# A fused state-space block on eight cores: prologue reordered, the first two units' dt and u spread by TensorE, the first chunk's loads issued one pair at a time

## The edit

The prologue's steps are done in another order and in halves:

- The pixel norms of the first layer are computed four columns at a time, each half ahead of the similarities that need it; three of the four numberings of the nearest word go from VectorE to GpSimd.
- The layer norm's scaling is split between VectorE (channels 0 to 127) and GpSimd (128 to 255). VectorE writes chunk 0's part straight into xs, in halves; before, it went through xn and a DMA.
- Silu, exp, ln and the steps of dt and u work on halves; z of chunk 0, with its silu, moves behind the start of the units.
- For units 0 and 1 TensorE spreads dt and u with a matrix of ones and zeros (`quarters`) into PSUM. ScalarE reads dt there for the decays and copies u to uq.
- The loads: chunk 1's xs goes first, then C's first group and the quarters 2 and 3 of dt and u, with a wait for the landing of dt 2 before the pair 3 and for the landing of u 2 before the quarters 0 and 1 of dt, which units 4 and 5 need; chunk 2's xs and C's second group come behind the landing of u 3.

```diff
+FIRST_UNITS = 2
-PE_FIRST = (["a_group0", "set_words", "a_norm0", "a_norm1"] + [f"a_sim{i}{k}" for i in range(4) for k in range(2)]
+PE_FIRST = (["a_group0", "set_words"]
+            + [n for h in range(2) for n in [f"set_norm{h}"] + [f"a_sim{i}{k}" for i in (2 * h, 2 * h + 1) for k in range(2)]]
             + ["set_dtw", "set_pb", "a_index0", "a_index1", "a_word00", "a_word10", "a_word01", "a_word11", "a_group1"]
-            + ["a_" + w for w in STATS] + ["prep_xc0", "prep_xc1", "prep_raw0", "prep_raw1", "prep_bc", "prep_z"])
+            + ["a_" + w for w in STATS] + ["prep_xc0", "prep_xc1", "prep_raw0", "prep_raw1", "prep_bc"])
...
 # SyncE
-            await_(su_mem, 2)
-            load_chunk(0, 0, "pro", -1)
-            store_c(0, 0)
-            store_dt(0, 0)
-            store_u(0, 0)
-            load_dt(0, 0)
-            load_u(0, 0)
+            load_chunk(1, 0, "pro", -1)
+            for h in range(2):
+                for full, src, kept, done in ((dt_copied, dt, dt_s, s_dtst), (u_full, u, u_s, s_ust)):
+                    await_(full, h + 1)
+                    if h == 0:
+                        sp.dma_start(kept[0, :, 0:HALF], src[:, 0:HALF]).then_inc(done, 16)
+                    else:
+                        sp.dma_start(kept[0, TURN:P, HALF:L], src[0:TURN, HALF:L]).then_inc(done, 16)
+                        sp.dma_start(kept[0, 0:TURN, HALF:L], src[TURN:P, HALF:L]).then_inc(done, 16)
+                if h == 0:
+                    store_c(0, 0)
             load_c(0, 0)
-            for q in range(1, NQ):
+            load_dt(0, 2)
+            load_u(0, 2)
+            await_(s_dtq[2], 16)
+            load_dt(0, 3)
+            load_u(0, 3)
+            await_(s_uq[2], 16)
+            for q in range(FIRST_UNITS):
                 load_dt(0, q)
-                load_u(0, q)
+            await_(s_uq[3], 16)
+            load_chunk(2, 0, "pro", -1)
             load_c(0, 1)
-            for c in range(1, 3):
-                load_chunk(c, 0, "pro", -1)
...
 # GpSimd
-            for name in ("a_mom0", "a_newton0", "a_mom1", "a_newton1", "a_scale0"):
+            for name in ("a_mom0", "a_newton0", "a_which0", "a_which1", "a_which2", "a_mom1", "a_newton1",
+                         "a_scale0", "a_scale1"):
...
 # ScalarE
             act.preload_act_table_set("silu_and_others")
-            for name in ("a_xn0", "a_xn1"):
-                do(name, "pro", -1, 0)
-            act.wait_ge(su_done, 1)
-            for name in ("prep_silu_x", "prep_raw0", "prep_raw1"):
+            do("set_silu0", "pro", -1, NC - 1)
+            do("a_xn0", "pro", -1, 0)
+            do("set_silu1", "pro", -1, NC - 1)
+            act.preload_act_table_set("natural_log_exp_and_others")
+            for name in ("prep_raw0", "set_exp0", "set_ln0", "prep_raw1", "set_exp1", "set_ln1", "prep_bc0", "prep_bc1"):
                 do(name, "pro", -1, NC - 1)
-            act.preload_act_table_set("natural_log_exp_and_others")
-            for name in ("prep_dt_exp", "prep_dt_ln", "prep_bc0", "prep_bc1"):
-                do(name, "pro", -1, NC - 1)
-
-            act.preload_act_table_set("silu_and_others")
-            do("prep_silu_z", "pro", -1, NC - 1)
-            act.preload_act_table_set("natural_log_exp_and_others")
+            do("a_xn1", "pro", -1, 0)
             for g in range(AHEAD):
                 decay(0, 0, g)
+                if g < FIRST_UNITS:
+                    for h in range(2):
+                        act.wait_ge(first_u, 2 * g + h + 1)
+                        last = act.activation(uq[:, g, h * HALF:(h + 1) * HALF], mb[:, (6, 0)[g] + h, :], ACT.Copy)
+                    last.then_inc(s_uq[g], 16)
...
 # VectorE
+                elif name.startswith("set_xs"):
+
+                    h = int(name[-1])
+                    dve.wait_ge(first_scaled, h + 1)
+                    for lo in (0, 1):
+                        last = dve.tensor_scalar(xs[DM * lo:DM * lo + DM, 0, PAD + lo + h * HALF:PAD + lo + (h + 1) * HALF],
+                                                 gt[0:DM, 0, h * HALF:(h + 1) * HALF], col[0:DM, C_G:C_G + 1],
+                                                 col[0:DM, C_B:C_B + 1], ALU.mult, ALU.add)
+                    last.then_inc(s_xs[0], 16)
...
-                do(f"a_which{i}", "pro", -1, 0)
+            do("a_which3", "pro", -1, 0)
...
+            for name in ("a_var0", "a_ctr0", "a_scale0", "set_xs0", "a_var1", "a_ctr1", "a_scale1", "set_xs1"):
+                do(name, "pro", -1, 0)
+            for name in ("set_dt0", "set_dt1"):
                 do(name, "pro", -1, NC - 1)
...
 # TensorE
-            spread_b(0)
+            def spread_first(rows, src, q, h):
+
+                pe.wait_ge(m_free[rows + h], banks.count["pro"][rows + h])
+                i = (q + TURN // 32 * h) % NQ
+                return pe.matmul(mb[:, rows + h, :], quarters[:, i, :], src[:, h * HALF:(h + 1) * HALF], start=True, stop=True)
+
+            for h in range(2):
+                pe.wait_ge(dt_copied, h + 1)
+                last = spread_first(0, dt, 0, h)
+                if h == 1:
+                    last.then_inc(first_dt, 1)
+                pe.wait_ge(u_full, h + 1)
+                spread_first(6, u, 0, h).then_inc(first_u, 1)
+                if h == 0:
+                    for bank in (4, 5):
+                        pe.wait_ge(m_free[bank], banks.count["pro"][bank])
+                    spread_b(0)
+            for h in range(2):
+                last = spread_first(2, dt, 1, h)
+            last.then_inc(first_dt, 1)
+            pe.wait_ge(decayed, 1)
+            for h in range(2):
+                spread_first(0, u, 1, h).then_inc(first_u, 1)
```

More of the change, by code:

```diff
@@ L96, in plan @@
             continue
+        if name.startswith("first") and kind != FIRST:
+            continue
         if name.startswith("prep") and kind == LAST and c == NC - 1:
@@ L201, in build @@
         product = mb[:, 6:8, :].rearrange("p h l -> p (h l)")
+        first_pair = [mb[:, 2 * i:2 * i + 2, :].rearrange("p h l -> p (h l)") for i in range(FIRST_UNITS)]
         dtq = sb("dtq", [P, NQ, L])
@@ L325, in build @@
         s_cst = sem("c_stored")
+        first_scaled = sem("first_half_scaled")
+        first_exp, first_less = sem("first_dt_exp"), sem("first_dt_exp_rounded")
+        first_ln, first_parts = sem("first_dt_ln"), sem("first_dt_parts")
+        first_dt, first_u = sem("first_dt_quarters"), sem("first_u_quarters")
         a_gsd = [sem(f"moments_ready{g}") for g in range(2)]
@@ L602, in do @@
                     pool.tensor_tensor(xt[:, j, :], xt[:, j, :], gt[:, j, :], ALU.add).then_inc(x2_done, 1)
+                elif kind == "pro":
+                    h = int(name[-1])
+                    pool.wait_ge(al_rs, h + 1)
+                    bank, use = banks(kind, b, (f"a_mean{h}", 0))
+                    pool.wait_ge(m_free[bank], use)
+                    v = gt[:, 1, h * HALF:(h + 1) * HALF]
+                    pool.tensor_tensor(v, v, rs[:, h, :], ALU.mult).then_inc(al_n, 1)
                 else:
@@ L658, in do @@
                 cut = slice(h * HALF, (h + 1) * HALF)
[L659 to L663, removed]
-                        act.preload_act_table_set("silu_and_others")
+                if name.startswith("set_silu"):
+                    bank, use = banks(kind, b, (f"prep_xc{h}", c))
+                    act.wait_ge(m_full[bank], use)
+                    act.activation(xc[:, par, cut], mb[:, bank, :], ACT.Silu,
+                                   bias=col[:, C_CONVB + h:C_CONVB + h + 1]).then_inc(x_silu, 1)
+                    act.wait_ge(x_silu, h + 1)
+                    act.sem_inc(m_free[bank], 1)
+                elif name.startswith("set_exp"):
+                    act.wait_ge(dt_abs, h + 1)
+                    act.activation(e_x[:, cut], e_x[:, cut], ACT.Exp, scale=-1.0).then_inc(first_exp, 1)
+                elif name.startswith("set_ln"):
+                    act.wait_ge(first_exp, h + 1)
+                    act.activation(ll[:, cut], e_x[:, cut], ACT.Ln, bias=1.0).then_inc(first_ln, 1)
+                elif name == "first_silu":
+                    act.preload_act_table_set("silu_and_others")
+                    for q in range(2):
+                        bank, use = banks(kind, b, (f"first_z{q}", c))
+                        act.wait_ge(m_full[bank], use)
+                        act.activation(zz[:, 0, q * HALF:(q + 1) * HALF], mb[:, bank, :], ACT.Silu).then_inc(z_silu, 1)
+                        act.wait_ge(z_silu, q + 1)
+                        act.sem_inc(m_free[bank], 1)
+                    act.preload_act_table_set("natural_log_exp_and_others")
+                elif name == "prep_silu":
+                    at_least(act, summed, 16 * (m - 2) + 1)
+                    at_least(act, y_taken, m - 1)
+                    act.preload_act_table_set("silu_and_others")
                     for own, out_, done in (("x", xc, x_silu), ("z", zz, z_silu)):
```

(65 more changed lines are left out.)

36 lines of the change are left out of this document (18 added, 18 removed).

## The program it belongs to

```python
x = x + L0(gn(x))    # gn: group norm over 8 channels
x = x + L1(gn(x))

def L0(x, words):    # each pixel: nearest of 256 words by cosine; the word replaces it if near enough
    sim = einsum('bchw,nc->bnhw', x / norm(x), words / norm(words))
    near = max(sim) > -0.25
    return where(near, words[argmax(sim)], x)

def L1(x):           # x as (b, l, c)
    chunks = layer_norm(x).reshape(B, L, 4, 64)            # 4 chunks of 64 channels for each image
    xi, z  = split(chunks @ in_proj.T)                     # 128 + 128
    xc     = silu(conv4(xi) + conv_b)                      # causal, depthwise
    dt, Bs, Cs = split(xc @ x_proj.T)                      # 4, 16, 16
    dt     = softplus(dt @ dt_proj.T + dt_b)
    h      = exp(dt * A) * h + (dt * xc) * Bs              # scan over l, 128 channels x 16 states
    y      = (sum_s(h * Cs) + xc * D) * silu(z)
    y      = y @ out_proj.T + skip * chunks
    return layer_norm(y) @ proj.T + proj_b
```

## Where the time went without the edit

| | |
|---|---|
| time, median of 3 runs | 653.87 us (653.07 to 654.19) |
| the profiled execution | 655.07 us, span of its slowest core 653.3 us |
| spans of the eight cores | 645.7 to 653.3 us |
| busy share: VectorE, GpSimd, TensorE, ScalarE | 81%, 59%, 58%, 49% |
| scan, 128x1024 | x128, 292.5 us busy, 2285 ns each |
| multiply by B, 128x1024 | x128, 157.6 us busy, 1231 ns each |
| spread load of a quarter, 512 KB | 8.0 us (dtq) and 8.5 us (uq) from issue to landing, median |
| TensorE's granted clock, 80 to 120 us, 150 to 180 us | 0.59, 0.50 of full speed |

### Profiler output for the unedited kernel

How to read it: one execution, slowest core, us unless ns; L and a number is a source line. 1 busy time by engine, 2 the same in 40 slices (tenths; PEclk the granted TensorE clock), 3 DMA queues, 4 the chain that set the end, 5 groups by cost and what they waited for, 6 DMA issues and landing times.

```text
span 653.3 us, 4590 instructions; the slowest of 8 cores (645.7 to 653.3 us)
## 1 busy us (share of the span) xinstructions
PE 376.8 (58%) x1208; PEld 126.8 (19%) x1208; DVE 529.3 (81%) x443; ACT 319.9 (49%) x383; POOL 388.5 (59%) x225
## 2 busy tenths in 40 slices
PE   1854461075978734884458257555966673446476
PEld 0722110021533201221012012111311120011012
DVE  2354421758799899799989999998999999999965
ACT  3213461459356655478157526843772377243403
POOL 1001100436947599579948977794799769966630
PEclk9967875585587975977578657958866877557569
DMA  5001107930570029203763493357115631840201
GB/s 171 0 1 66 32 4 209 267 102 20 150 221 34 32 76 256 91 3 99 202 184 97 115 273 131 110 175 233 32 37 167 220 96 52 229 142 32 96 2 64
DMA packets 23458, 73.88 MB, mean 113 GB/s; under 512 B 3204, under 2 KB 3716, under 8 KB 22920
## 3 DMA queue, kind: packets, MB, share of 16 engines
q1 hardware_dynamic: 22432, 71.84, 36.9%
q10 hardware_dynamic: 1000, 1.74, 0.9%
HBM read 56.27 MB, written 13.11 MB: 106 GB/s over the span
## 4 chain that ended last, share of the span: by engine, by line
DVE 43%; PE 14%; POOL 13%; issue 11%; DMA 9%; ACT 6%; SPq 2%; DVEq 0%; POOLq 0%; ACTq 0%
DVE state L1083 24%; DVE banks L1075 14%; POOL state L623 8%; DMA xs<-xn 3%; DMA dtq<-dt_scratch 2%; DMA uq<-u_scratch 2%; PE banks L1238 2%; PE banks L1341 2%; PE banks L1286 2%; DMA ym<-in_words 1%; PE banks L1369 1%; PE banks L1319 1%; PE banks L1299 1%; PE banks L1436 1%; ACT decays L828 1%
## 5 line engine op out<-in xcount | busy, mean ns | idle before, releaser
L623 POOL TENSOR_TENSOR state<-state,cg 128x1024 f32<-128x1024 f32 x127 | 296.7, 2353 | 135.0 <-DVE state L1083 101.5
L1083 DVE TENSOR_TENSOR_SCAN state<-decays,banks 128x1024 f32<-128x1024 f32 x128 | 292.5, 2285 | 4.6 <-DVE where L993 0.5
L828 ACT ACTIVATE decays<-dtq,a_neg 128x1024 f32<-128x1024 f32 x128 | 143.3, 1142 | 164.6 <-DMA dtq<-dt_scratch 104.6
L1075 DVE TENSOR_TENSOR banks<-banks,uq 128x1024 f32<-128x1024 f32 x128 | 157.6, 1231 | 37.6 <-DMA uq<-u_scratch 18.0
L1369 PE MATMUL banks<-state,late_w 128*32 128x512 f32 x512 | 102.6, 828 | 51.0 <-POOL state L623 50.9
L1351 PE MATMUL banks<-bcs,late_w 32*128 32x512 f32 x128 | 53.2, 913 | 104.9 <-DVE banks L1075 97.8
L1238 PE MATMUL banks<-xs,wtap 128*128 128x512 f32 x64 | 39.3, 771 | 46.2 <-DMA xs<-xn 30.1
L1351 PEld LDWEIGHTS banks<-bcs,late_w 32*128 32x128 f32 x128 | 14.0, 252 | 138.8 <-issue 138.8
L1369 PEld LDWEIGHTS banks<-state,late_w 128*32 128x32 f32 x512 | 13.9, 125 | 121.5 <-POOL state L623 99.6
L579 POOL TENSOR_TENSOR gsm<-gm 128x2 f32<-128x2 f32 x4 | 0.8, 192 | 55.9 <-DVE gm L981 55.9
L1238 PEld LDWEIGHTS banks<-xs,wtap 128*128 128x128 f32 x64 | 15.4, 254 | 73.4 <-issue 41.7
(11 more groups left out here) (176 smaller groups left out, 487.1 us busy)
## 6 DMA issues: line engine op xcount, KB each, us to landing
dtq<-dt_scratch SPq DMA_DIRECT2D x32, 512.0 KB, 8.0
uq<-u_scratch SPq DMA_DIRECT2D x32, 512.0 KB, 8.5
cg<-c_scratch SPq DMA_DIRECT2D x32, 512.0 KB, 4.5
xs<-xn SPq DMA_DIRECT2D x16, 256.0 KB, 5.0
x_scratch<-xt SPq DMA_DIRECT2D x2, 1024.0 KB, 6.2
dt_scratch<-rl SPq DMA_DIRECT2D x8, 256.0 KB, 2.2
dt_scratch<-rl SPq DMA_DIRECT2D x16, 128.0 KB, 2.5
u_scratch<-e_z SPq DMA_DIRECT2D x8, 256.0 KB, 2.2
```

The costliest lines, as they stand in the source:

```text
L623: pool.tensor_tensor(v, v, cg[:, k % C_SLOTS, :], ALU.mult).then_inc(gated, 1)
L828: act.activation(decays[:, n % DECAYS, :], dtq[:, g % NQ, :], ACT.Exp, scale=a_neg[:, g:g + 1]).then_inc(decayed, 1)
L1075: dve.tensor_tensor(product, bp, uq[:, g % NQ, :], ALU.mult).then_inc(bx_done, 1)
L1083: dve.tensor_tensor_scan(state[:, n % STATES, :], decays[:, n % DECAYS, :], product, 0.0, ALU.mult, ALU.add).then_inc(scanned, 1)
```

## Timing with the edit

Run time went down by 3.0%.

The kernel after the change takes 634.0 us (median of 4 runs, 631.82 to 637.34), beside 654.03 us for the one before (4 runs, 653.07 to 654.61): a ratio of 0.970, 95% interval 0.9645 to 0.9754. It is 20.0 us faster, where 30.5 were forecast, and lies above the range of 615 to 632.

What follows compares the result with a forecast made beforehand. VectorE was taken to set the pace over 128 units, behind a serial prologue. Savings of 3.5, 9, 9.5 and 9.3 us sum to 31 us, giving 622.6; with 1 us given back, 623.5 us, range 615 to 632.

Steps and rivals of the forecast that it cites:

- The first: First layer's norms: half of the 32 matmuls come later, beside the picks, and three numberings leave VectorE; about 3.5 us saved.
- The second: Scaled moments to u: VectorE writing xs in halves, exp and ln by halves, cut 24.1 us to about 15; 9 us.
- The third: From u to the first multiply: matmuls and ScalarE copies, about 4 us, replace a 13.66 us store and spread load; 9.5 us.
- the fourth term: First to fifth multiply: 24.5 us where four units need 14.1; chunk 1's xs load issued first; 9.3 us saved.
- 1 us given back to TensorE's waits in the first turn: Allowance in the first turn, where PE's clock is already low: 1 us of the saving lost to PE waits.
- The strongest way to the other side: Late pair loads and PE's low clock make VectorE wait several us in most chunks, eating 31 us: 657; slower given 0.02.

## Afterwards

### Why the prediction was wrong by a third

The forecast was 623.5 us from four savings on the path to the fifth multiply: 3.5 us in the first layer, 9 from the layer norm to u, 9.5 in the spread of u, 9.3 between the first multiply and the fifth. The kernel took 634.0.

**The main cause of the gain.** The units start earlier, by the shorter prologue. The first multiply starts 20.1 us earlier as a mean of eight cores (111.1 to 91.0), the fifth 21.1 and the last 20.1 (621.5 to 601.4); the time fell by 20.0. With the old order of norms and numberings put back the last multiply came 5.0 us later and the kernel took 637.4 us; with the spread of units 0 and 1 put back on DRAM, in the old order of loads, it came 3.6 later, 636.75 us. The larger rest, 11.5 us of the 20.1, is not split by a run: by the two traces 7.2 us lie between the numbering and the completed u (12.4 less 5.2).

**The three terms ahead of the first multiply held in sum.** Forecast 22.0, measured 20.1: 5.2 in the first layer (3.5 forecast), 7.2 to u (9), 7.7 in the spread (9.5). The first came out larger since the picks, which start 3.7 us earlier, also follow each other faster without the numberings between them: the four start within 8.1 us (26.72 to 34.78), where it was 9.7 (30.40 to 40.10). The second was right for the stretch that it named: from the scaled moments to u it was 24.1 us as a mean and is 15.3, 8.8 less. But VectorE now writes the first half of xs (1.92 us) ahead of the moments of the second half, and these are done 1.6 us later behind the numbering than before (32.5 us, where it was 30.9). The third left about 4 us between u and the first multiply, and it is 3.9; the forecast took it off the 13.66 us of the slowest core, where the mean of eight cores was 11.6. Not all of it counts, either: in half of the cores TensorE's spread ran at the low clock, which moved the first multiply by 2.6 us there but the fifth by 0.4 (counted from u), and with the spread back on DRAM the first came 5.9 us later and the last only 3.6.

**The step that failed was the fourth term.** The forecast took the late xs load of chunk 1 as what holds TensorE at the projection, and with it the fifth unit; with that load issued first, four units should have taken 15.2 us of the 24.5. They took 24.0 as a mean of eight cores (25.0 before): 1.0 us saved, where 9.3 were forecast, and this alone is 8.3 of the missing 10.5. (Counted from u, the fifth multiply came 8.7 us earlier, 27.9 us behind it and not 36.6, where the third and fourth term together had 18.8.) The xs load did go out of the way. In its place came a chain that the change itself builds. ScalarE got the silu of chunk 0's z, which the kernel before did ahead of the first unit, behind the decay of unit 4; the decays of units 3 and 4 wait for their quarters of dt; and the projection needs the banks of z. In the slowest core TensorE stood 16.28 us at the projection, for ScalarE; the granted clock fell from 1.00 to 0.50 in that time, and the projection took 6.55 us, with the spread of B behind it. With the silu moved ahead of the decay of unit 2, where ScalarE was idle 2 to 5 us in four of the eight cores, the projection took 3.67 us in the same core, the first to the fifth multiply 16.1 us, near what was forecast, and the kernel 629.7 us.

**Even a right fourth term would not have reached the end.** With the silu moved, units 4 to 8 took 20.5 us where they take 16.1 otherwise. The silus of chunk 1 and the sums of the next image fill ScalarE's list there; while VectorE waited 7 to 10 us for unit 4 (from multiply to multiply 10.5 to 13.8 us by core, less 3.6), they were done in its shadow. With those sums cut to a sixteenth of the pixels (which gives another result), units 4 to 8 took 16.7 us again, though the kernel took 628.6 us, only 1.1 less. So about half of the 8 us that the silu costs is real (634.0 to 629.7), and the other half was covering work that comes out as soon as it goes. The forecast's 1 us given back to TensorE's waits in the first turn did not see this; 0.9 us is what was lost between units 8 and 127 in the change itself.

**The strongest way to the other side** had the loads in pairs land late and a low clock make VectorE wait in most chunks, which eats all 31 us and ends at 657; eating 31 would end at 653.9, so the 657 holds a loss of 3 more that the forecast doesn't account for. The landings were late (units 2 and 3 waited 1.85 and 3.16 us for u in the slowest core), but from unit 8 on the kernel runs as before, 470.2 us to unit 127 against 469.3, and the mean granted clock of the cores is no lower (0.735 to 0.748, where it was 0.720 to 0.734). The waits for landings cost nothing in the time: without them the kernel took 632.7 us, and 630.6 beside 629.7 when the silu was moved as well. The Trainium skill ("DMA: Bandwidth & Descriptors", Anatomy of one DMA) gives a transfer issued by GpSimd a fixed cost of about 2.0 us; SyncE issues the ones here, and if it held for them, three waits in a row could cost some 6 us, an estimate from that page. The trace shows a part of it: in the slowest core the DMA engines were busy 0.18 of the time from 97 to 99 us, and 0.98 without the waits. But the quarters that the units need came no earlier without them, since other loads then shared the rate: the median of a dt quarter went from 7.8 to 12.3 us in that core, and the decay of unit 4 started at 104.7 us, 104.8 with the waits.

### What to carry to other kernels

When a change removes the wait that a row names, look at the engine that waited and list everything it must pass before the instruction in question, with what each of these waits for on the other engines, in their lists; here the change had put a table load and two silus into ScalarE's list behind two loads, and the new chain let the fifth unit go only 1 us sooner after the first than the old one had. A wait of the busiest engine hides other engines' work, so the gain from removing it is bounded by the work that these must still do in that stretch, and should be summed for them too. In a long steady pipeline a saving arrives at the end whole when it stands ahead of everything that the first units wait for: 5.1 us in the first layer, ahead of u, gave 5.0 at the last multiply. A saving behind that point, at the first multiply, does not: of 5.9 us there 3.6 arrived.

### What the runs showed of the hardware

**The same short chain of matmuls at two clocks.** In the kernel after the change some cores did the spread of dt and u at the full 2.4 GHz and others at 1.2, by when the clock fell. The windows of core 2 and core 3 (PE busy, PEld, DVE, ACT, POOL, then the granted clock, DMA share, GB/s), first core 2:

```profile
84.50:87.00 2.50, 2.42 (x8) 0.62 (x7) 2.36 (x4) 1.50 (x2) 0.00 (x0) 1.00 0.52 162
```

and core 3:

```profile
84.50:87.00 2.50, 2.50 (x6) 0.51 (x4) 2.21 (x4) 1.34 (x2) 0.00 (x0) 0.50 0.45 138
```

The timeline of core 3 at the spread of u's second half, and at the first multiply:

```profile
89.46 1.78 PE L1486 MATMUL banks<-e_z,state 128*128 128x512 f32 x2
...
91.97 1.23 DVE L1138 TENSOR_TENSOR banks<-banks,uq 128x1024 f32<-128x1024 f32 x1 [5.20 <-ACT uq L938]
```

The two matmuls took 1.78 us there and 1.02 in core 2, the spread of B ahead of them 2.08 and 1.13, the two of dt's second half in between 2.08 and 1.12; VectorE waited 5.20 us for the copy of u, not 2.61. The clock had been 0.83 in both cores from 70 to 80 us. A path that goes through TensorE behind a stretch with gaps should be given both prices.

**VectorE and GpSimd in each other's way.** The two rows of the layer norm's scaling in core 2 of the kernel after the change:

```profile
66.38 1.76 POOL L629 TENSOR_TENSOR gt<-gt,rs 128x512 f32<-128x512 f32 x1 [10.83 <-ACT rs L679]
67.06 1.92 DVE L1083 TENSOR_SCALAR xs<-gt,early_w 64x512 f32<-64x512 f32 x2
```

GpSimd's multiply took 1.76 us, where two of them took 2.50 before, 1.25 each. VectorE's two writes into xs took 1.92 us together, where another of its scalar operations with as many elements a partition (128x512) takes 0.43; the single ones lie between 0.54 and 1.36 us. The Trainium skill ("SBUF — State Buffer", SBUF: two separate sides) says that VectorE and GpSimd share a pair of ports that one of them holds for a whole instruction while the other stands still; a VectorE instruction with two inputs in SBUF, as the multiply here, is one that uses them. The trace agrees: GpSimd's row is longer by 0.5 us beside VectorE's multiply that runs to 67.02, and VectorE's first write starts at 67.06, while GpSimd's runs to 68.14. In the kernel before it was GpSimd that came first (core 5):

```profile
71.61 2.50 POOL L612 TENSOR_TENSOR gt<-gt,rs 128x512 f32<-128x512 f32 x2 [11.03 <-ACT rs L651]
73.52 1.14 DVE L1022 TENSOR_TENSOR gt<-gt,rs 128x512 f32<-128x512 f32 x1 [0.17 <-ACT rs L651]
```

There GpSimd's two multiplies keep their 1.25 us each, to 74.11, and VectorE's multiply, started at 73.52, takes 1.14 us where it takes 0.69 otherwise: the one that starts second is the one that gets longer. No run was made to take the two apart. By these rows it costs each half about 1 us (1.92 less twice 0.43), an estimate.

**A table switch.** Each ACT_TABLE_LOAD in these traces takes 1.28 us. The Trainium skill ("ScalarE: Activation LUTs", What ACT_TABLE_LOAD costs) gives about 1283 ns for the load, and the rows agree.
